# Two one-column steps of a layer norm in another instruction form, one GpSimd floor with two bounds, and one unused reduction left out

## What was changed

Two of the five one-column steps of `ln_scale` have as their second operand a column of one value per partition. Before, that column was a tensor operand of a scalar-tensor-tensor instruction; now it is the second scalar of a tensor-scalar instruction, given by address (a pointer). Both forms compute the same. GpSimd's floor of one x tile now has two operations, a minimum with 3e38 and the maximum with the floor, in place of the maximum alone. A maximum over all partitions, whose result nothing reads, is left out.

```diff
@@ build, gpsimd, start @@
             po.affine_select(out=ident[:, :], in_=ident[:, :], compare_op=ALU.not_equal, fill=1.0, base=0,
                              pattern=[[-1, P]], channel_multiplier=1).then_inc(const_ready, 1)
-            po.wait_ge(const_ready, 3)
-            po.partition_all_reduce(col(WARM), col(WARM), P, RMAX).then_inc(const_ready, 1)
@@ gpsimd, round_y @@
                 if QSEQ[m] in Q_FLOOR_POOL:
                     po.wait_ge(d_done, m + 1)
-                    po.tensor_scalar(d, d, FLOOR, None, ALU.max).then_inc(floored_pool, 1)
+                    po.tensor_scalar(d, d, BIG, FLOOR, ALU.min, ALU.max).then_inc(floored_pool, 1)
@@ vector, ln_scale @@
                 step(dve.reciprocal(a, s))
                 step(dve.tensor_scalar(r, v, a, a, ALU.mult, ALU.mult))
-                step(dve.scalar_tensor_tensor(r, r, -3.0, a, ALU.add, ALU.mult))
-                dve.scalar_tensor_tensor(ln_col(t, L_NMR), ln_col(t, L_SUM), -1.0 / D, r, ALU.mult, ALU.mult) \
+                step(dve.tensor_scalar(r, r, -3.0, a, ALU.add, ALU.mult))
+                dve.tensor_scalar(ln_col(t, L_NMR), ln_col(t, L_SUM), -1.0 / D, r, ALU.mult, ALU.mult) \
                     .then_inc(scale_done, 1)
```

More of the change, by code:

```diff
@@ L18 @@
 AX_X = mybir.AxisListType.X
-RMAX = bass.bass_isa.ReduceOp.max
 P = 128
@@ L44 @@
 FLOOR = 1.5 * 2.0 ** 14
+BIG = 3e38
 X_UNITS = C_UNITS = OWN_U + REST_U
```

## The program it belongs to

```python
def _layernorm(x, axis=-1, eps=1e-05):
    m = jnp.mean(x, axis=axis, keepdims=True)
    v = jnp.var(x, axis=axis, keepdims=True)
    return (x - m) / jnp.sqrt(v + eps)

def _fp8_quant_dequant(x):                     # one scale for a whole tensor, over all four batches
    amax = jnp.max(jnp.abs(x))
    scale = FP8_E4M3_MAX / jnp.maximum(amax, EPS)
    q = jnp.clip(x * scale, -FP8_E4M3_MAX, FP8_E4M3_MAX).astype(jnp.float8_e4m3fn)
    return q.astype(jnp.float32) / scale

# x, ctx [4, 1024, 1024]; mask [4, 1, 1024]; factors [8, 1024, 1024]; bias [1024]
a = _layernorm(x)
x = x + einsum('bmk,bkn->bmn', _fp8_quant_dequant(a), _fp8_quant_dequant(ctx)) + mask
n = _layernorm(x)
x = x + einsum('btd,rde->bte', n, factors) / math.sqrt(8) + bias
```

## Baseline

| | |
|---|---|
| time, median of 2 runs | 234.18 us (234.15 to 234.21) |
| the profiled execution | 234.81 us |
| its span, slowest core (core 4) | 232.9 us |
| spans of all cores | 227.4 to 232.9 us |
| VectorE busy | 184.9 us, 79% |
| ScalarE busy | 153.8 us, 66% |
| TensorE matmuls busy | 122.1 us, 52% |
| GpSimd busy | 92.4 us, 40% |

### Profiler output for the unedited kernel

One profiled execution on the slowest core, in us unless ns is written; L12 is line 12 of the kernel. 1 busy time (PEld: TensorE's weight loads), 2 busy tenths in 40 slices (PEclk: granted clock), 3 DMA queues, 4 the chain that ended last, 5 costly groups with the idle time before them and its releaser, 6 DMA issues.

```text
span 232.9 us, 2191 instructions; the slowest of 8 cores (227.4 to 232.9 us)
## 1 busy us (share of the span) xinstructions
PE 122.1 (52%) x709; PEld 88.0 (38%) x714; DVE 184.9 (79%) x220; ACT 153.8 (66%) x229; POOL 92.4 (40%) x55
## 2 busy tenths in 40 slices
PE   6300035333600000000996588787949797799995
PEld 2000025222500000000771254654528395688884
DVE  0369499989997999767899999999999999981111
ACT  2596999999999908990399984758880673440000
POOL 1000079899300004999200059564899603000000
PEclk9999999999999999999999999799977999999999
DMA  5999999999999999999999675029920100021111
GB/s 157 259 300 309 353 346 336 346 346 331 346 338 343 329 355 335 276 318 336 357 333 298 253 256 196 0 84 305 411 103 0 41 9 23 25 70 48 50 63 48
DMA packets 9232, 52.59 MB, mean 226 GB/s; under 512 B 1026, under 2 KB 3074, under 8 KB 3076
## 3 DMA queue, kind: packets, MB, share of 16 engines
q1 hardware_dynamic: 9220, 52.44, 67.3%
HBM read 50.34 MB, written 2.10 MB: 225 GB/s over the span
## 4 chain that ended last, share of the span: by engine, by line
DVE 36%; DMA 22%; PE 21%; issue 10%; ACT 8%; SPq 1%; ACTq 1%; DVEq 0%
PE ps_f L823 17%; DMA xo<-x_own 8%; DMA wq<-c_rest 7%; DVE cmx L538 7%; DMA stage<-c_rest 6%; DVE wq L579 4%; DVE ctxo L574 4%; DVE sqm L543 4%; DVE ln L654 3%; ACT ps_att L435 2%; DVE f_lo L668 2%; DVE xo L643 2%; ACT f_hi L424 2%; PE ps_att L750 2%; DVE f_lo L700 2%
## 5 line engine op out<-in xcount | busy, mean ns | idle before, releaser
L721 PE MATMUL ps_t<-ident,nbuf 128*128 128x128 f32 x128 | 25.0, 360 | 48.0 <-POOL nbuf L368 24.0
L823 PE MATMUL ps_f<-f_hi,xnT 128*128 128x256 f16 x256 | 45.4, 281 | 5.4 <-DVE f_lo L700 3.7
L721 PEld LDWEIGHTS ps_t<-ident,nbuf 128*128 128x128 f32 x128 | 20.5, 188 | 54.5 <-POOL nbuf L368 30.0
L823 PE MATMUL ps_f<-f_lo,xnT 128*128 128x256 f16 x128 | 36.0, 282 | 0.0
L543 DVE TENSOR_REDUCE sqm<-ps_att 128x1 f32<-128x1024 f32 x22 | 26.3, 1217 | 9.3 <-ACT ps_att L435 9.3
L823 PEld LDWEIGHTS ps_f<-f_hi,xnT 128*128 128x128 f16 x256 | 25.8, 101 | 9.9 <-issue 6.3
L750 PE MATMUL ps_att<-wq,xqT 128*128 128x512 bf16 x107 | 25.4, 380 | 5.7 <-DVE wq L579 5.5
L742 PE MATMUL ps_t<-ident,sc 128*128 128x128 f32 x4 | 1.5, 374 | 46.8 <-DVE sc L630 26.2
L390 POOL TENSOR_TENSOR xnT<-xnT,dscr 128x1024 f32<-128x1024 f32 x6 | 14.2, 2360 | 26.7 <-ACT dscr L448 26.7
L708 DVE SCALAR_TENSOR_TENSOR xo<-ps_f,sc,xo 128x256 f32<-128x256 f32 x16 | 7.7, 481 | 17.5 <-PE ps_f L823 17.5
L424 ACT ACTIVATE f_hi<-stage 128x1024 f32<-128x1024 f32 x18 | 18.8, 1045 | 0.6 <-DMA stage<-x_rest 0.5
(11 more groups left out here) (126 smaller groups left out, 348.2 us busy)
## 6 DMA issues: line engine op xcount, KB each, us to landing
stage<-x_rest SPq DMA_DIRECT2D x9, 1024.0 KB, 21.1
stage<-fac SPq DMA_DIRECT2D x8, 1024.0 KB, 17.4
stage<-c_rest SPq DMA_DIRECT2D x7, 1024.0 KB, 14.8
ctxo<-fac SPq DMA_DIRECT2D x6, 1024.0 KB, 6.5
wq<-c_rest SPq DMA_DIRECT2D x5, 1024.0 KB, 15.1
xo<-x_own SPq DMA_DIRECT2D x4, 1024.0 KB, 11.3
ctxo<-c_own SPq DMA_DIRECT2D x4, 1024.0 KB, 27.0
wq<-x_rest SPq DMA_DIRECT2D x3, 1024.0 KB, 34.7
```

The source lines that it names most:

```text
L721: last = pe.transpose(dst[:, k * P:(k + 1) * P], src[:, k * P:(k + 1) * P], ident[:, :])
L823: last = pe.matmul(dst, nT[:, t, s, k * P:(k + 1) * P], ff[:, cb, k, :], start=(k == 0 and i == 0), stop=(k == KT - 1 and i == len(parts) ...
```

## Timing with the edit

The edit saved 4.2% of the run time.

| | kernel before | with the change |
|---|---|---|
| median time, same chip | 234.95 us (10 runs, 232.41 to 235.5) | 224.81 us (11 runs, 223.86 to 230.07) |
| ratio, 95% interval | | 0.9578 (0.9548 to 0.9608) |
| slowest core's span, profiled execution | 232.9 us | 223.1 us |
| spans of all cores | 227.4 to 232.9 us | 219.4 to 223.1 us |
| VectorE busy | 184.9 us | 178.0 us |

The change makes the kernel 4.2% faster, about 9.9 us at 234.95 us. The ratios leave out disturbed executions, in which some cores run at a lower TensorE clock; the first comparison of the pointer steps alone had only two undisturbed ones, which is why its interval is wide.

The account below looks back on a forecast made before the run. VectorE was taken to bound the kernel from the first attention products to the first feed-forward product, TensorE behind it. The sum was 234.2 - 4.6 - 1.3 = 228.3 us, with a range of 226.0 to 231.0 us.

Parts of the forecast that it names:

- GpSimd's floor: GpSimd's floor of one x tile, in idle stretches of GpSimd far from the end's path: 0 us.
- the mechanism: The two one-column steps, 1.56 and 2.26 us long, wait for GpSimd; two tensor operands suffer this, the pointer form doesn't.
- the unused reduction: The all-partition maximum that nothing reads, in idle stretches of GpSimd far from the end's path: 0 us.
- TensorE's later gaps: Behind the first feed-forward product, gaps that hang on VectorE: the last three tiles close about 1.3 us of them.
- The size of the term: Up to 172 us, five tiles' steps fall from 8.9 us to 2.7 us, so VectorE gains 6.2 us.
- What of it arrives: At the first feed-forward product 4.6 us arrive, as other engines bound in places between the tiles.
- The discount of 1.6 us: Between VectorE's gain of 6.2 us and the 4.6 us let arrive at the first feed-forward product.
- The prediction's rival: Collision moves to the factors' larger two-operand steps, TensorE's later gaps stay: some 3 us arrive, 231.2 us; within 2%: 0.24.

## Review

### Why the prediction had the mechanism right and the size too small

The main cause of the measured 4.2% is that two of VectorE's one-column steps per tile no longer wait for GpSimd. With these two steps alone in pointer form the kernel took 0.9674 of its time (0.9627 to 0.9722), 7.7 of the 9.9 us. Two steps of the prediction failed: it let only a part of the steps' saving arrive, and it put the unused reduction at 0. A third term, TensorE's later gaps, was too large.

*The mechanism: right.* The prediction read the long one-column steps as waits for a GpSimd instruction, because they ended when one ended and a pointer step ran through beside it in 0.27 us. After the change all these steps take 0.21 to 0.22 us on every core, with GpSimd's additions running beside some of them. With GpSimd's factor additions cut to half their columns, and the steps in the old form, the steps' total over 8 tiles fell from 12.1 to 8.1 us, and a long one ended at 140.77 us where GpSimd's work ended at 140.76. The Trainium skill says the same in "SBUF — State Buffer", section "Who interferes with whom": a VectorE instruction with two SBUF inputs contends with a GpSimd instruction that reads SBUF, one with at most one such input outside the two-port modes does not, and the pair of ports that the two engines share is an exclusive lock. The traces here agree: the form with two tensor operands took up to 2.3 us and the pointer form never over 0.22.

*The size of the term: right.* The steps of five tiles were to fall by 6.2 us up to the feed-forward; on the slowest cores' profiles they fell from 8.9 to 2.2 us, 6.7 us, as the new form takes 0.21 us and not 0.27. The mean over the cores is 6.4 us (8.5 to 2.1).

*What of it arrives: the step that failed.* The prediction let only 4.6 of these 6.2 us reach the first feed-forward product, since other engines would bind between the tiles. The stretch from the first attention add to the feed-forward fell from a mean of 33.0 us to 26.7, and to 26.6 with the pointer steps alone, so 6.4 us arrived, all that the steps lost. With GpSimd's additions halved and the steps in the old form it was the same: the steps fell by 3.7 us ahead of the feed-forward (8.5 to 4.8), and the stretch by 3.7 (33.0 to 29.3). On core 5 VectorE's busy time fell by 7.2 us and the stretch by 7.0, and the time in which VectorE was in no instruction was 1.1 us before and 1.3 after. ScalarE's norm hung on these steps and moved with them: on the slowest cores its waits for them fell from 11.8 to 5.0 us in total. The discount of 1.6 us had no row behind it.

*TensorE's later gaps: too large for the whole change.* 1.3 us were to come from the last three tiles. The stretch from the first feed-forward product to VectorE's first write of the second half of the factors' low part fell by 0.3 us on average between the two profiles. Over the three profiled kernels with the old steps and GpSimd's full additions it is 33.6 us and over the four with the new ones 33.0, a gain of 0.6. Larger two-operand steps still meet GpSimd there: an x tile's rounding took 3.39 us on the slowest core, against 1.22 us beside an idle GpSimd. The prediction's rival, that the collision is only moved to such larger steps, is thus real there, but small: as a mean of the 8 cores that rounding took 2.57 us before the change and 2.85 after.

*The unused reduction: counted as 0, and wrong.* GpSimd was idle around it, and so it seemed free. Left out alone it gave a ratio of 0.9930 (0.9885 to 0.9975); left out beside the pointer steps it took the ratio from 0.9674 to 0.9601, 1.7 us. It shows in the input: the last context maximum, which waits for the last transfer of the input, starts 1.5 us sooner with it left out (107.0 against 108.5 us, mean of 8 cores in a profiled execution of each on one chip).

*GpSimd's floor: counted as 0, and right.* It takes 1.04 us in place of 2.81, and the whole change and the change without it (0.9578 and 0.9601) have intervals that overlap. Alone, with the old steps, it made the kernel 0.5% slower.

The sum is 7.7 us of the steps and 1.7 of the reduction; the remaining 0.5 of the 9.9 us is within the intervals. Of the 7.7 us the profiles place 6.4 ahead of the feed-forward and 0.6 in the stretch behind that; where the other 0.7 lies is open.

### What to carry to other kernels

A one-column VectorE instruction with two SBUF tensor operands can cost as much as the GpSimd instruction that it meets: look for groups whose shortest is 0.16 us and whose mean is 1.2 us, and see whether their ends fall on GpSimd's. If one operand is a column, give it as a pointer scalar.

Where one engine is in instructions for all but a few per cent of a stretch, a saving on it should be counted in full, until a wait of that engine in the same stretch shows something else. And an idle engine's unused work isn't free until what it does to the input's transfers is known.

### What the runs showed that was not expected

The reduction over all partitions takes 0.38 us, but GpSimd is held up ahead of it. Timeline of GpSimd, kernel before, core 4:

```profile
1.49 0.29 POOL L353 TENSOR_SCALAR_AFFINE_SELECT ident<-ident 128x128 f32<-128x128 f32 x1 [0.32 <-issue]
13.10 0.38 POOL L356 PARTITION_ALL_REDUCE sc<-sc  x1 [11.32 <-issue]
```

For 11.3 us it waits for nothing that the profile shows. The Trainium skill, "GPSIMD Engine Reference", section "Instruction dispatch", says that the first call into freshly loaded code pays a load of some 6 us with no visible instruction; the gap here is about twice that, and no run here shows what fills it. How it delays the input is open as well: the queues list the same instruction packets with and without the reduction.

GpSimd's one-operation tensor-scalar on 128x1024 f32 takes 2.81 us and the two-operation form 1.04 us, though it does more. Timeline of GpSimd, kernel with the change:

```profile
89.60 1.04 POOL L384 TENSOR_SCALAR dscr<-dscr 128x1024 f32<-128x1024 f32 x1 [30.21 <-ACT dscr L459]
```

The mean granted TensorE clock of the cores, over the executions that the ratios rest on, is 0.985 to 0.987 in the kernel before and 0.985 to 0.986 with only the floor or only the reduction changed, and 0.992 to 0.994 in every kernel with the pointer steps and in the one with half the additions. Core 4 of the kernel before waited 3.5 us for VectorE and then ran its first feed-forward product's 24 matmuls in 5.28 us, at a granted clock of 0.50 (1.2 GHz); core 5 with the change waited 0.9 us and took 2.78 us at 1.00 (2.4 GHz).

```profile
172.63 5.28 PE ps_f L823 x24
```

```profile
161.89 2.78 PE ps_f L821 x24
```

These are pieces of the chain that ended last, of the kernel before and with the change. The same two stretches in the window view (length, then busy us and instructions of PE, PEld, DVE, ACT and POOL, then the granted TensorE clock, the DMA share and GB/s):

```profile
172.63:177.91 5.28, 5.28 (x25) 3.75 (x26) 5.21 (x7) 1.25 (x3) 5.28 (x3) 0.50 0.00 0
```

```profile
161.89:164.67 2.78, 2.78 (x24) 2.23 (x24) 2.78 (x1) 2.71 (x5) 2.54 (x2) 1.00 1.00 404
```

In the three profiled kernels with the old steps and full additions, 11 of 24 cores ran this product in 4.1 to 5.3 us at a granted clock of 0.50 to 0.75, and in the four with the new steps 1 of 32. The 11 had waited 2.0 to 3.5 us for VectorE just before it, the other 13 cores 1.0 to 2.8 us. So the slower product goes with the longer idle time ahead of it, but no run varied that alone. No profile shows it costing the kernel anything: the stretch from there to the second half of the factors has a mean of 33.4 us on the 11 cores and 33.7 on the 13, and behind it the time to the last computing instruction is the same 25.2 us on all.
